# Statistics and normalisation of the first dense tiles moved into the last attention iteration

**Profile.** One profiled execution on the slowest core, in us unless ns is written; L12 is line 12 of the kernel. 1 busy time (PEld: TensorE's weight loads), 2 busy tenths in 40 slices (PEclk: granted clock), 3 DMA queues, 4 the chain that ended last, 5 costly groups with the idle time before them and its releaser, 6 DMA issues.

```text
span 714.1 us, 16420 instructions
## 1 busy us (share of the span) xinstructions
PE 628.9 (88%) x4858; PEld 476.8 (67%) x4859; DVE 519.6 (73%) x995; ACT 409.5 (57%) x861; POOL 351.5 (49%) x453
## 2 busy tenths in 40 slices
PE   2599999957568999999999955999999999769997
PEld 2388888844447878777777842676667766547775
DVE  8667777642566888888888857788888888665643
ACT  5123343322257777878778735888787877642310
POOL 4736665450067677777767626455446421231200
PEclk9999999997659999999999998999999999999999
DMA  6324665529723332323233236555454421000112
GB/s 237 103 98 165 204 229 184 220 95 341 287 86 119 104 102 97 109 90 113 91 102 103 89 104 159 88 110 88 89 104 89 101 44 45 2 1 29 60 61 88
DMA packets 32358, 82.75 MB, mean 116 GB/s; under 512 B 4477, under 2 KB 4477, under 8 KB 31550
## 3 DMA queue, kind: packets, MB, share of 16 engines
q1 hardware_dynamic: 20718, 50.26, 20.0%
q0 software_dynamic: 11600, 31.99, 17.6%
HBM read 59.43 MB, written 24.38 MB: 117 GB/s over the span
## 4 chain that ended last, share of the span: by engine, by line
PE 66%; DVE 13%; issue 7%; ACT 6%; DMA 3%; POOL 2%; DVEq 2%; ACTq 1%; SPq 0%; POOLq 0%
PE bank L1348 34%; PE bank L1564 7%; PE bank L1533 7%; PE bank L1547 5%; PE bank L1333 4%; PE bank L1508 3%; PE bank L1577 2%; ACT w_hi L743 2%; DVE w_lo L1120 2%; DMA xn<-xx_dram 1%; POOL id L385 1%; DVEq L389 1%; ACT act L762 1%; DVE st L952 1%; DVE hT_lo L1133 1%
## 5 line engine op out<-in xcount | busy, mean ns | idle before, releaser
L584 POOL TENSOR_TENSOR w_lo<-w,w_hi 128x352 fp32r<-128x352 f32 x117 | 107.6, 949 | 48.6 <-ACT w_hi L737 48.5
L800 ACT ACTIVATE prob<-bank,negm 128x512 f32<-128x512 f32 x128 | 87.0, 688 | 31.8 <-DVE negm L1187 30.6
L1187 DVE TENSOR_REDUCE negm<-bank 128x1 f32<-128x512 f32 x128 | 81.6, 680 | 4.1 <-PE bank L1533 2.9
L737 ACT ACTIVATE w_hi<-w 128x704 fp32r x78 | 61.7, 793 | 34.0 <-PE bank L1348 28.0
L518 POOL TENSOR_SCALAR ve<-mv 128x1 f32<-128x1 f32 x51 | 11.4, 223 | 128.9 <-DVE mv L1182 69.3
L1533 PE MATMUL bank<-kraw,xq 64*128 64x512 f32 x256 | 69.7, 617 | 1.6 <-ACT xq L788 1.6
L1194 DVE COPY pT<-bank 128x512 f32<-128x512 f32 x64 | 43.9, 686 | 28.3 <-PE bank L1547 28.3
L1564 PEld LDWEIGHTS bank<-pT,vraw 128*64 128x64 f32 x1024 | 56.1, 137 | 11.4 <-issue 11.4
L1547 PEld LDWEIGHTS bank<-ident,prob 64*128 64x128 f32 x1024 | 37.7, 138 | 36.9 <-issue 36.9
L1564 PE MATMUL bank<-pT,vraw 128*64 128x128 f32 x1024 | 62.2, 274 | 0.0
L1348 PE MATMUL bank<-w_hi,x2T_hi 128*128 128x352 f32 x156 | 54.0, 346 | 1.4 <-DVE x2T_lo L1109 1.4
(11 more groups left out here) (236 smaller groups left out, 1665.3 us busy)
## 6 DMA issues: line engine op xcount, KB each, us to landing
y_dram<-ysb SPq DMA_DIRECT2D x39, 256.0 KB, 2.1
w<-w1T_in SPq DMA_DIRECT2D x8, 704.0 KB, 4.3
craw<-ctxT_in SPq DMA_DIRECT2D x4, 1024.0 KB, 7.7
xn<-xx_dram SPq DMA_DIRECT2D x4, 1024.0 KB, 9.1
xs<-xx_dram SPq DMA_DIRECT2D x4, 1024.0 KB, 8.5
kraw<-ctx_in SPq DMA_DIRECT2D x16, 256.0 KB, 2.7
vraw<-ctxT_in SPq DMA_DIRECT2D x16, 256.0 KB, 2.7
out<-res SPq DMA_DIRECT2D x16, 256.0 KB, 2.0
```

The source lines that it names most:

```text
L584: pool.tensor_tensor(buf(w1_lo, i, H2), first_weights(e, i), f32(buf(w1_hi, i, H2)), ALU.subtract).then_inc(w1_lo_pool, 1)
L737: sc.activation(w1_hi[:, i * H2:(i + 2) * H2], first_weights(e, i, 2), copy).then_inc(w1_hi_done, 1)
L800: sc.activation(prob[:, j * S:(j + 1) * S], score_bank(u, r), ACT.Exp, bias=negm[:, j:j + 1], accum_out=esum[:, i:i + 1]).then_inc(s_exp, 1)
L1187: v.tensor_reduce(negm[:, m % RING:m % RING + 1], score_bank(u, r), X, ALU.max, negate=True).then_inc(s_max, 1)
```

**Old kernel.**

- median of 3 runs: 718.32 us (717.4 to 719.85)
- profiled execution: 715.91 us, span 714.1 us
- TensorE matmuls (PE) busy: 628.9 us, 88%
- VectorE (DVE) busy: 519.6 us, 73%
- ScalarE (ACT) busy: 409.5 us, 57%
- GpSimd (POOL) busy: 351.5 us, 49%
- chain that ended last: PE 66%, DVE 13%, issue 7%, ACT 6%, DMA 3%

**Task.**

```python
def _L1_xattn_ref(q, k, v, gamma):              # 8 heads, scores, softmax, values
    qk = jnp.einsum('bhdq,bhdl->bhql', qh, kh) * scale
    sm = jax.nn.softmax(qk, axis=-1)
    ret = jnp.einsum('bhql,bhdl->bhdq', sm, vh)
    return gamma * ret.reshape(B, Dv, Lq)

def _L1_ffn_ref(x, W_base, b_base, W_router, A_w, B_w):
    y = jnp.einsum('bsd,od->bso', x, W_base) + b_base
    logits = jnp.einsum('bsd,ed->bse', x, W_router)
    topk_vals, topk_idx = jax.lax.top_k(logits, TOP_K)
    gates = jax.nn.softmax(topk_vals, axis=-1)
    h = jnp.einsum('bsd,erd->bser', x, A_w)
    expert_outs = jnp.einsum('bser,eor->bseo', h, B_w) * SCALE
    ...
    return y + fused
...
x = x + jnp.tanh(g_xattn[1]) * _L1_xattn_ref(_layernorm(x, axis=-1), ctx_2048, ctx_2048, L1_xattn_gamma)
x = x + jnp.tanh(g_ffn[1]) * _L1_ffn_ref(_layernorm(x, axis=-1), L1_ffn_W_base, L1_ffn_b_base, L1_ffn_W_router, L1_ffn_A_w, L1_ffn_B_w)
```

**Change tried.** The statistics of dense tiles 0, 1 and 2 are issued on VectorE at the end of attention steps u = 2, 3 and 4, and those of tile 3 at the end of u = 5. Before, they were issued in u = 5, 6, 6 and 7. The normalisation of tiles 0 and 1 is issued on ScalarE at the end of u = 4 and 5; before, both were issued in u = 6. `G4` is 4, `AHEAD` is 7, `TT` is 16. TensorE's and GpSimd's programs are unchanged.

```diff
@@ ScalarE
             def step3(t):
                 if t >= 0:
                     lowT3(t)
-                if 0 <= t + AHEAD + 1 < TT:
+                if 2 <= t + AHEAD + 1 < TT:
                     xf3(t + AHEAD + 1)
                 if 0 <= t + AHEAD < TT:
                     xT3(t + AHEAD)
@@
             for u in range(10):
                 step4(HEADS // 4 - 1, u)
+                if u in (4, 5):
+                    xf3(u - 4)
                 for t in DENSE_AT.get(u, ()):
                     step3(t)
@@ VectorE
                     low3(t)
                 if t >= 1:
                     result(t - 1)
-                if 0 <= t + AHEAD + 2 < TT:
+                if G4 <= t + AHEAD + 2 < TT:
                     stats3(t + AHEAD + 2)
                 if 0 <= t + AHEAD < TT:
                     xT3(t + AHEAD)
@@
             for u in range(10):
                 step4(HEADS // 4 - 1, u)
+                if u in (2, 3, 4):
+                    stats3(u - 2)
+                if u == 5:
+                    stats3(3)
                 for t in DENSE_AT.get(u, ()):
                     step3(t)
```

**Predicted.** TensorE bounds the last attention iteration up to about 610 us, then a chain of latencies through all engines bounds the handover. A 2.4 us gain less 0.3 us cost, net 2.1 us, gave 716.2 us, range 714.6 to 718.2 us.

**After the run.** Run time went down by 0.51%.

The change took 714.52 us, median of 14 runs (712.38 to 717.73), against 717.6 us for the kernel before in 14 runs (715.59 to 722.01). The ratio is 0.9949, 95% interval 0.9929 to 0.997: about 0.5% faster, 3.1 us by the medians. The profiled execution after took 712.59 us, its span 710.8 us.

The account below looks back on a forecast made before the run.

Parts of the forecast that it names:

- The path: Handover to the dense stage: tile 0, normalised early, lets its transpose follow the value products at once, 1.37 us earlier.
- up to 2.1 us were forecast: ScalarE's copy of the first dense transpose: up to 2.1 us earlier, the second normalisation no longer standing ahead of it.
- The gain at the router product: Handover, at the router product: 2.4 us gained from the earlier copy and from taking out tile 3's statistics.
- up to 0.9 us were allowed: VectorE in the handover: taking out tile 3's statistics gives 0.9 us at most, some ending in waits for ScalarE.
- The cost: Between 602 and 610 us: three early statistics, about 1.0 us each, make score maxima later; 0.3 us charged.
- The step that failed: Last attention iteration: most of the delay to the score maxima falls into the lead they have, leaving 0.3 us.
- The dearer rival: Attention steps with a statistic: late maxima stop TensorE three times 1.0 us, gain only 1.37 us; 719.9 us; slower given 0.08.
- The net of the handover: Handover to the end: 2.4 us gain less 0.3 us cost, net 2.1 us, should reach the kernel's end.
- the 1 us allowed for TensorE's clock: Stretch from 642 us, clock 0.59 of full: a shorter or longer fall moves the sum either way by about 1 us.

**Why the prediction missed narrowly.**

The main cause of the gain is the handover from the last attention iteration to the dense stage. From the transposes of attention step u = 2 to the first router product the kernel before took 25.36 us and the changed one 23.16 us, in both of its traces: 2.20 us less. A second trace of the kernel before took 26.54 us there, with a fall of TensorE's clock inside the stretch; with added matmuls that kept the clock up it took 25.35 us. Behind the stretch the work took as long as before, 16.33 us to the second router product before and 16.32 and 16.33 us after.

- **The path was right, its shares were not.** The forecast was that the first dense transpose would follow the value products at once, that its copy would no longer stand behind the second normalisation, and that VectorE would lose a statistic ahead of the attention's last products. The transpose started 2.54 us after the transposes of u = 6, before 3.98 us, and the copy 3.23 us after them, before 5.42 us: 2.19 us earlier, where up to 2.1 us were forecast. But the forecast credited this to the early normalisations. With the normalisations alone put back to their old place the transpose still started after 3.36 us, and the whole handover gave 1.38 us; the early normalisations are worth 0.82 us, and the rest comes with the early statistics. With the statistics of tile 3 put back it gave 1.28 us; their place is worth 0.92 us.

- **The gain at the router product was sized too low.** 2.4 us were forecast behind step u = 6, and 3.09 us were measured (14.13 to 11.04 us). Of them 2.19 us were there at the copy. For the statistics of tile 3 up to 0.9 us were allowed, and only about 0.3 us counted, because some of it would end in waits for ScalarE. It came in full, 0.90 us behind the copy. These statistics also headed a chain: statistics, GpSimd's rate and shift, then a normalisation for which ScalarE waited 2.87 us before. With them put back ScalarE again waited 2.71 us, and the 0.92 us were lost at the end of that chain.

- **The cost was sized too low by a factor of three.** 0.3 us were charged for three early statistics of about 1.0 us each, and 0.89 us were paid (11.23 to 12.12 us between the transposes of u = 2 and of u = 6), the same in every run that moved the statistics, with the normalisations moved or not. Most of the added work did fall into time in which VectorE had been idle, as forecast: 2.08 of 2.97 us. The step that failed was to let nearly all of it do so. VectorE had 2.74 us of idle time in this stretch and kept 0.66 us, and the chain of waits ran through its statistics. The dearer rival, in which each statistic stops TensorE for its whole length, did not come either.

- **Part of that cost is not the statistics' own time.** VectorE's small scaling of the inverse sums (128x8) took 0.23 us before and 0.64 us in the changed kernel. The early statistics had put off VectorE's attention product, and with it GpSimd's addition of that product to x, by 0.93 us (from the transposes of u = 2 on, 4.54 us instead of 3.61 us), the scaling by only 0.14 us. So the two met: the addition ran from 606.09 to 607.36 us, the scaling ended at 607.39 us. In all five traces with early statistics it met it and took 0.63 or 0.64 us; in the three without, the addition was over and it took 0.23 us. It was not run by itself, so this reading is argued from those traces. The Trainium skill (SBUF — State Buffer, "SBUF: two separate sides") says that VectorE and GpSimd share one pair of ports as an exclusive lock, which the first holds for its whole instruction, where VectorE's instruction has two inputs in SBUF or runs in a mode that uses two ports; by that rule, if the scaling is such an instruction, the traces agree, with an end 0.03 us behind GpSimd's.

- **The net of the handover was 2.2 us where 2.1 us were forecast**, because the two errors nearly cancelled (0.69 us too little gain, 0.59 us too little cost). That near-agreement is luck and no proof of either term.

- **So the time left the range by other terms.** The measured 714.52 us lie 1.7 us below the 716.2 us forecast, and 0.08 us below the range of 714.6 to 718.2 us. Only 0.1 us of that is the handover's. 0.7 us are the start of the sum: 718.32 us was a median of only three runs, and with 14 runs it was 717.6 us (717.87 and 717.34 us in two further sets of 31 and 20). The remaining 0.9 us were to be covered by the 1 us allowed for TensorE's clock, which was too small: a fall took 1.5 us in the first trace of the kernel before, and one took 2.8 us in the second trace of the changed one (17.79 us against 15.00 us from the second router product to the low-rank product of tile 3).

- **What those 0.9 us are is not settled.** The first two traces made it look like the clock, for it fell at 642 us before and not after. But the changed kernel, run again, stood at 0.51 from 640 to 646 us, and the kernel before, run again, had its fall at 618 to 626 us instead. With matmuls of unused results in TensorE's waits, which kept the clock at 1.00 from u = 2 until the last matmuls in both traces, the kernel before took 715.7 us and the changed one 713.19 us; that is 2.5 us apart. The interval of the ratio, 0.9929 to 0.997, is 2.2 to 5.1 us of 717.6 us and holds the handover's 2.2 us at its edge; a smaller share of falls in the changed kernel would fit too, and was not shown. Executions also differ ahead of the change: in the eight traces the transposes of u = 2, behind the same work, began between 600.36 and 602.93 us.

**What to carry to other kernels.**

At a handover between two stages, follow the chain through all engines. An instruction in one engine's queue delays everyone who waits for what stands behind it, and where a reply of another engine hangs on it, moving it into the stage before can be worth about its whole time (here 0.92 us for one tile's statistics of about 1.0 us). Against it, count the receiving engine's idle time, and do not expect to use all of it: here VectorE went from 8.49 of 11.23 us busy to 11.46 of 12.12 us, and 0.89 us of the 2.97 us of added work came out as a longer stretch. Look also at what its later instructions will now meet on other engines. Before a difference in the granted clock is credited to a change, take a second trace of each kernel; compare stretches between fixed instructions, not times from the start of the span.

**What the hardware showed that was not expected.**

The clock of TensorE fell to 1.2 GHz (0.50 of 2.4 GHz) in different places in executions of one program: behind 642 us for about 3.4 us or behind 618 us for nearly 7 us (a mean of 0.57 over 8.00 us) in the kernel before, behind 639 us for nearly 7 us or, in the last attention iteration and the dense stage up to 700 us, not at all in the changed one. Ahead of each fall TensorE had been waiting repeatedly: in the kernel before it was busy 1.87 of 4.40 us up to 642.80 us in the first trace and 2.94 of 4.60 us up to 618.60 us in the second, in the changed kernel, run again, 1.32 of 3.00 us up to 639.00 us. Such waits did not always bring a fall: the changed kernel's first trace was busy 1.50 of 4.00 us from 637 to 641 us, and the kernel before 6.12 of 11.00 us from 615 to 626 us, with the clock at 1.00 throughout and for some 15 us behind each. The Trainium skill (TensorE: Matmul & The Clock Gate, "Part 1: The HAM clock gate") says that the window in which activity is watched runs free of the kernel, so that the number of slow matmuls at a kernel's start differs from run to run; these falls lie in the middle of the kernel, and the two pairs of traces agree in that they differ from execution to execution.

A few cheap matmuls of unused results in the waits, 21 of them in 19 us, took 1.6 to 2.2 us off the kernel before, whose handover stretch kept its length to 0.01 us. Its trace shows the clock at 1.00 where the two traces without them had fallen.
